# Loading every second piece of a weight matrix through ScalarE's DMA queue

### What is the reference?

```python
def ternarize(W, threshold):                 # threshold = 0.05
    absW = jnp.abs(W)
    delta = threshold * jnp.max(absW)        # needs all of W
    mask = absW > delta
    alpha = jnp.sum(jnp.where(mask, absW, 0.0)) / jnp.maximum(jnp.sum(mask), 1)
    return alpha * jnp.sign(W) * mask

# x (128, 64, 512), W1 (2048, 512), W2 (512, 2048), all float32
c = jnp.einsum('bct,bcd->bdt', x, weights[itok])
h = gelu(c @ ternarize(W1).T + b1)
y = h @ ternarize(W2).T + b2
scale = jnp.max(jnp.abs(y)) / 7 + 1e-8
out = x + jnp.clip(jnp.round(y / scale), -7, 7) * scale
```

### What does the change do?

Pieces 0, 2, 4 and 6 of W1 stay with SyncE. Pieces 1, 3, 5 and 7 are issued by ScalarE, after its load of the conditions and ahead of its load of b1. The semaphores are the same, one for each piece. `LOADS` is 8, `QUARTER // 2` is the size of one piece, and `cond_loaded` and `b1_loaded` are waited for by VectorE alone.

```diff
-            def load_weight(to, source, pieces, loaded):
+            def load_weight(to, source, pieces, loaded, which=None):
                 size = KT * H // pieces
-                for c in range(pieces):
+                for c in range(pieces) if which is None else which:
                     part = slice(c * size, (c + 1) * size)
                     sp.dma_start(to[:, part], source[:, part]).then_inc(loaded[c], 16)
 
-            load_weight(w1s, W1.rearrange("p c k h -> p (c k h)"), LOADS, w1_loaded)
+
+            load_weight(w1s, W1.rearrange("p c k h -> p (c k h)"), LOADS, w1_loaded, range(0, LOADS, 2))
             load_direct(0)
             load_direct(1)
             load_weight(w2s, W2.rearrange("p j n -> p (j n)"), WCH, w2_loaded)
@@ the scalar engine's program @@
             act.dma_start(condb[:, :], cond.rearrange("(a b) -> a b", a=1).to_broadcast([P, B])).then_inc(cond_loaded, 16)
+            for c in range(1, LOADS, 2):
+                part = slice(c * QUARTER // 2, (c + 1) * QUARTER // 2)
+                act.dma_start(w1s[:, part], W1.rearrange("p c k h -> p (c k h)")[:, part]).then_inc(w1_loaded[c], 16)
             act.dma_start(b1t[:, :], b1).then_inc(b1_loaded, 16)
```

### Where does the old version spend its time?

How to read it: one execution, slowest core, us unless ns; L and a number is a source line. 1 busy time by engine, 2 the same in 40 slices (tenths; PEclk the granted TensorE clock), 3 DMA queues, 4 the chain that set the end, 5 groups by cost and what they waited for, 6 DMA issues and landing times.

```text
span 981.5 us, 16508 instructions
## 1 busy us (share of the span) xinstructions
PE 898.0 (91%) x6200; PEld 535.1 (55%) x6200; DVE 741.9 (76%) x1219; ACT 633.3 (65%) x720; POOL 156.2 (16%) x184
## 2 busy tenths in 40 slices
PE   2999999999999999999999999999999999999500
PEld 2544444757657484857667584857544444444200
DVE  7997859899797979798997979798664554332592
ACT  6787937668594958677684949586673837245290
POOL 4400241121204021121203030121302000000000
PEclk9999999999999999999999999999999999999855
DMA  9501222221204030222103040302204040105898
GB/s 339 166 2 39 50 54 47 50 49 39 58 0 96 0 92 4 48 48 48 48 10 86 0 95 1 78 18 50 54 1 95 3 128 0 43 0 192 287 399 361
DMA packets 24333, 78.06 MB, mean 80 GB/s; under 512 B 3952, under 2 KB 4080, under 8 KB 23792
## 3 DMA queue, kind: packets, MB, share of 16 engines
q1 hardware_dynamic: 20032, 73.41, 24.9%
q0 software_dynamic: 3840, 3.94, 1.6%
q10 hardware_dynamic: 432, 0.34, 0.1%
HBM read 60.89 MB, written 16.78 MB: 79 GB/s over the span
## 4 chain that ended last, share of the span: by engine, by line
PE 61%; issue 18%; DVE 10%; ACT 5%; DMA 3%; POOL 1%; DVEq 0%; SPq 0%; POOLq 0%; ACTq 0%
PE ps L524 31%; PE ps L644 25%; PE ps L541 3%; PE ps L489 2%; DMA yx<-in_x 2%; ACT y L803 1%; ACT y L919 1%; DVE st L1064 1%; DVE hs L985 1%; DVE st L1133 1%; DVE y L1254 1%; ACT xs L754 1%; DVE xs L1030 1%; DMA odd<-in_itok_B 1%; ACT g L771 1%
## 5 line engine op out<-in xcount | busy, mean ns | idle before, releaser
L524 PE MATMUL ps<-yc,wts 128*128 128x512 f16 x1892 | 424.0, 379 | 1.0 <-ACT g L880 0.6
L524 PEld LDWEIGHTS ps<-yc,wts 128*128 128x128 fp8e4 x1892 | 183.6, 98 | 222.4 <-ACT g L880 1.1
L880 ACT ACTIVATE g<-ps,b1t,st 128x512 f32<-128x512 f32 x160 | 122.4, 770 | 43.8 <-PE ps L524 35.1
L400 POOL DMA_INDIRECT odd<-in_L_cond_weights,odd x112 | 128.0, 1143 | 49.3 <-issue 32.0
L771 ACT ACTIVATE g<-ps,b1t,st 128x512 f32<-128x512 f32 x96 | 74.5, 777 | 73.3 <-PE ps L524 62.8
L985 DVE SCALAR_TENSOR_TENSOR hs<-g,st,hs 128x512 f16<-128x512 f32 x96 | 70.7, 750 | 65.7 <-ACT hs L776 61.3
L541 PE MATMUL ps<-wts,hs 128*128 128x512 fp8e4 x512 | 112.2, 379 | 0.0
L644 PE MATMUL ps<-y,hs 128*128 128x256 fp8e4 x960 | 108.3, 272 | 0.0
L1239 DVE SCALAR_TENSOR_TENSOR hs<-y,st,hs 128x1024 f16<-128x1024 f32 x80 | 102.1, 1277 | 0.0
L417 POOL PARTITION_ALL_REDUCE st<-st x32 | 13.8, 430 | 537.8 <-DVE st L1007 452.8
L644 PEld LDWEIGHTS ps<-y,hs 128*128 128x128 f16 x960 | 91.6, 98 | 10.6
(11 more groups left out here) (169 smaller groups left out, 1036.2 us busy)
## 6 DMA issues: line engine op xcount, KB each, us to landing
yx<-in_x SPq DMA_DIRECT2D x36, 512.0 KB
y<-in_x SPq DMA_DIRECT2D x20, 512.0 KB
y<-in_x SPq DMA_DIRECT2D x5, 1024.0 KB, 10.1
y<-in_L_ffn_W SPq DMA_DIRECT2D x8, 512.0 KB, 8.0
y<-in_L_ffn_W SPq DMA_DIRECT2D x4, 1024.0 KB, 20.4
hs<-in_x SPq DMA_DIRECT2D x8, 512.0 KB, 6.0
out<-hs SPq DMA_DIRECT2D x8, 512.0 KB, 13.2
out<-y SPq DMA_DIRECT2D x3, 1024.0 KB, 14.4
```

The lines of the kernel that those rows point to most:

```text
L400: nc.gpsimd.indirect_dma_start(out=wg[:, j, :], out_offset=None, in_=w_rows[:, :], in_offset=bass.IndirectOffsetOnAxis(ap=ids[:, j:j + 1], ...
L524: last = nc.tensor.matmul(psH[:, j % HB, :], weights, csp[:, a, k, :], start=(k == 0 and a == 0), stop=(k == KT - 1 and a == 1))
L880: nc.scalar.activation(g[:, q % HB, :], psH[:, q % HB, :], ACT.Gelu, bias=b1t[:, q:q + 1], scale=ascale).then_inc(g_made, 1)
```

### What were the times without the change?

| | before |
|---|---|
| time, median of 3 runs | 978.33 us (978.16 to 979.33) |
| the profiled execution's own time | 983.3 us |
| its span, first to last instruction | 981.5 us |
| mean granted TensorE clock | 0.972 |
| PE busy | 898.0 us (91%) |
| DVE busy | 741.9 us (76%) |
| ACT busy | 633.3 us (65%) |
| POOL busy | 156.2 us (16%) |
| DMA, mean over the span | 80 GB/s |

### What was expected?

The prediction took VectorE and the transfers of W1 together to bound the first stage; a stage 7.6 to 9.1 us later, with some 0.5 us perhaps coming back, gave 978.3 + 8.0 = 986.3 us, range 981.5 to 989.5.

### What happened to the run time?

New time over old: 1.0093, so slower.

| | before | after |
|---|---|---|
| time, median of 5 runs | 978.47 us (978.16 to 979.33) | 987.34 us (986.22 to 987.97) |
| ratio | | 1.0093, 95% interval 1.0082 to 1.0103 |
| the profiled execution's own time | 983.3 us | 987.89 us |
| its span | 981.5 us | 986.1 us |
| mean granted TensorE clock | 0.972 | 0.968 |

The change made the kernel 8.9 us slower. The two spans differ by only 4.6 us because the profiled execution of before was an unusually long one; a second profile of the same kernel, among the experiments, has a span of 977.5 us and is the one to compare with.

A forecast was written before the change was run, and what follows sets the result against it.

The forecast's parts named there:

- No gain from the split: First stage, loads of W1: splitting the issues saves SyncE some 2.5 us, but bytes set the pace, so no gain expected.
- Turns between the queues: First stage, DMA queues: they alternate by packet whatever its size, so b1 lands at 17 to 18.5 us instead of 8.2.
- first term: End of the first stage: VectorE's wait for b1 makes it 7.6 to 9.1 us later, at 25 to 26.5 us.
- give-back: After VectorE's late reductions: some 0.5 us may come back where VectorE waited for GpSimd or TensorE.

### Why was the prediction right?

**The cause.** The prediction said that b1, the 8 KB load now issued behind four 512 KB pieces of W1 in ScalarE's queue, would land late and hold up VectorE, which waits for it before its second reduction. That is what happened and what cost the time. b1 was in flight for 15.1 us in place of 7.0 and landed at 19.2 us in place of 8.2; VectorE stood still for 10.06 us; the maximum of W1 was complete at 27.3 us in place of 17.4; the kernel went from 978.5 to 987.3 us. With the queues left as the change made them and only VectorE's wait for b1 and its reduction moved behind the maximum and the first mask of W1, the kernel took 978.1 us. With b1 issued ahead of the pieces it took 980.2 us, with b1 in the middle of them 981.4 us, and with all of W1 in one queue and b1 behind it 984.3 us. The loss follows the place of b1, with the split and without it.

**No gain from the split.** The prediction said that bytes set the pace of W1, not issues, so that 2.5 us less of issuing on SyncE would bring nothing. It holds. The split took SyncE's issuing of W1 from 5.16 to 2.12 us, and the last piece landed later, at 17.7 us against 16.1. The reason is in the DMA view of the first 60 us (rate in slices of 1.5 us), of the kernel before and then of the kernel after:

```profile
GB/s 0 136 186 235 401 407 426 426 389 399 381 381 392 404 437 396 426 399 415 426 369 161 167 216 109 44 0 19 25 22 22 22 22 22 5 0 0 0 0 0
...
GB/s 0 136 173 194 423 415 426 418 391 388 385 379 383 429 408 411 426 426 426 415 385 161 227 217 48 0 0 0 11 0 0 5 22 0 22 22 22 22 22 29
```

From 6 to 30 us the engines move about 400 GB/s, with one queue and with two, and ahead of 6 us the second queue doesn't raise the lower rate either. With the split, SyncE's next loads, the blocks of x, share that rate with ScalarE's last pieces: by 17.7 us SyncE's queue had moved 3.19 MB, of which its four pieces of W1 are 2.1 MB. The Trainium skill, "DMA: Bandwidth & Descriptors", section "Rules for kernel authors", says that spreading DMAs over several issuing engines doesn't raise bandwidth and saves only issue time; the trace agrees.

**Turns between the queues: right in kind, too short in size.** The prediction read from the trace before that the two queues take turns whatever the size of a transfer: the conditions' 64 KB landed with piece 0, b1's 8 KB with piece 1. The Trainium skill, same page, section "Queues, rings and completion order", states it as a rule: each DMA engine goes round robin between the queues that have work, a packet at a time. The trace agrees, as the pieces land in pairs. So do the bytes: from 7.5 to 16 us of the kernel after, SyncE's queue moved 1.68 MB and ScalarE's 1.67 MB. With b1 issued ahead of the pieces, piece 1 landed at 10.4 us and piece 7 at 18.9; with b1 behind them, at 9.3 or sooner and at 17.7. So 8 KB held each of ScalarE's pieces back by 1.1 us or more. The bytes of b1 can't cost that: at 400 GB/s 8 KB would take 0.02 us, by our estimate, and 512 KB 1.3 us, which is about one piece of SyncE's that goes by while ScalarE's queue spends its turn on b1.

The size was missed. The prediction put ScalarE's last piece at 16 to 17 us, b1 at 17 to 18.5, and the end of the stage 7.6 to 9.1 us later; measured were 17.7, 19.2 and 9.9 us (9.7 against the second profile). It gave no count for this step, and its range has no room for the turn that SyncE's first block of x takes ahead of piece 7. The rows of the trace before give the size, as an estimate: if that turn is as long as a piece's, the time of eight more pieces follows the first landing at 6.3 us, not of seven. The mean distance of the landings before is (16.14 - 6.28) / 7 = 1.41 us, so the last piece comes at 6.3 + 8 x 1.41 = 17.6 us.

**What came back.** The prediction expected some 0.5 us back from waits between VectorE and GpSimd or TensorE in the first stage. Nothing came back there. Against a second profile of the kernel before, the maximum of W1 was 9.73 us later, VectorE's last piece of the ternary W1 9.71 us (it began at 47.84 us in place of 38.13), and VectorE's last operations of all 9.74 us. The time moved by 8.9 us, about 0.9 us less, and the two profiles show the difference in the last stores: the end came 17.3 us after VectorE's last operation in place of 18.4. So the prediction's first term was too small by about 1.4 us (8.35 in the middle of its range, 9.73 measured), and its give-back was too small by about 0.4 us and in the wrong place. The two errors cancel in part, and that 986.3 us stands only 1 us from the measured 987.3 is to that extent luck.

**Still open.** Why the last stores end sooner. From VectorE's last operation to the end, single profiles took 17.8 to 18.4 us for before (twice) and for the one-queue kernel with the wait for b1 moved, and 16.3 to 17.5 us for the five with a later first stage, one of them without a split. The DMA engines move 20.9 MB in all of them from the scale of y to the end, at about 420 GB/s until the last few us. A single profile of each kernel can't tell a rule from scatter, and no run tested it. Here too lies what became of a maximum that was complete 1.8 us sooner, with one queue and the wait moved, and brought no shorter time than the split with the wait moved (978.7 against 978.1 us): VectorE's last operations were still 1.6 us sooner, and the end followed 17.8 us after them in place of 16.3.

### What carries over to other kernels?

In these runs a small load was as late as the large ones ahead of it in its queue (8 KB landed at 8.2 us ahead of them, at 19.2 us behind four). Before loads are put into a queue, list what already stands there and who waits for it. If the consumer takes its inputs in a fixed order, one late small input holds up all work behind it, so move either the load ahead or the wait back to where the value is needed; moving the wait was worth more here (978.1 us against 980.2), since the small load put ahead cost ScalarE's large ones a turn. Where the DMA engines move the same rate with one queue and with two, as here, a second queue only changes the order of landings, and it lets transfers from further down the first queue compete with the ones that are needed now.

### What did the runs show of the hardware that was not expected?

TensorE's granted clock fell while it had little to do in the first stage. In the kernel after, TensorE had no work from 26.2 to 29.9 us. Its mean granted clock was 1.00 from 26 to 28 us, 0.70 from 28 to 30, 0.50 (the lower of its two levels, 1.2 GHz) from 30 to 34, and 1.00 (2.4 GHz) again from 36 us on. The stretch from 30 to 40 us, in the kernel after and then in the second profile of before (us, busy time of each engine, granted clock, DMA share, GB/s):

```profile
30.00:40.00 10.00, 7.90 (x24) 2.56 (x25) 9.35 (x14) 6.44 (x9) 2.74 (x2) 0.72 0.65 156
...
30.00:40.00 10.00, 10.00 (x63) 6.59 (x62) 9.36 (x18) 5.79 (x7) 3.21 (x4) 1.00 0.72 162
```

The first matmuls after the gap, which count the mask of W1, from the timeline of the kernel after:

```profile
29.91 5.30 PE L553 MATMUL ps<-y,odd 128*128 128x512 f16 x12 [3.71 <-DVE y L1087]
35.40 1.14 PE L553 MATMUL ps<-y,odd 128*128 128x512 f16 x4 [0.19 <-DVE y L1087]
```

And from the second profile of before:

```profile
25.92 3.62 PE L552 MATMUL ps<-y,odd 128*128 128x512 f16 x16
```

That is 442 ns for each matmul (5.30 / 12) against 226 (3.62 / 16). It cost nothing that shows, as VectorE's work set the time there: its shift against the second profile of before was 9.73 us ahead of the slow matmuls and 9.71 us behind them. One long gap isn't needed for it. With all of W1 in one queue and b1 behind it, TensorE had work for 1.6 of the 4 us from 30 to 34 us, in pieces, and its mean granted clock from 36 to 38 us was 0.50 as well.
